# An LSTM's output gate in one VectorE operation, with the half moved to ScalarE's copies

### What is the reference?

```python
def step(carry, x_t):
    x = x_t
    for l, (w_ih, w_hh, bias) in enumerate(layer_params):
        h, c = carry[l]
        gates = x @ w_ih.T + h @ w_hh.T + bias
        i_g, f_g, g_g, o_g = jnp.split(gates, 4, axis=-1)
        i_g, f_g = jnp.exp(i_g), jnp.exp(f_g)
        g_g, o_g = jnp.tanh(g_g), jax.nn.sigmoid(o_g)
        c = f_g * c + i_g * g_g
        h = o_g * jnp.tanh(c)
        new_carry.append((h, c))
        x = h
```

### What was edited?

The output gate's tanh is no longer turned into a sigmoid. The `tensor_scalar` that did so goes; one `scalar_tensor_tensor` forms (tanh + 1) * tanh(cell), which is twice the state. The two copies of the turned state, which ScalarE made before as well, scale by 0.5. The counts of the `cell_part` semaphore follow, two increments a step in place of three.

```diff
@@ keep_state0
-                e.activation(h0T[:, t % 2], ps[:, 2, 0:P].rearrange("p (c b) -> p c b", c=DC), ACT.Identity
+                e.activation(h0T[:, t % 2], ps[:, 2, 0:P].rearrange("p (c b) -> p c b", c=DC), ACT.Identity, scale=0.5
                              ).then_inc(hT_ready[0], 1)
@@ keep_state1
-                             ACT.Identity).then_inc(hT_ready[1], 1)
+                             ACT.Identity, scale=0.5).then_inc(hT_ready[1], 1)
@@ lstm_cell
-                e.wait_ge(cell_part[l], n * 3 - 1)
+                e.wait_ge(cell_part[l], n * 2)
                 e.tensor_tensor(cst[:, l], ltmp[:, l, 0], ltmp[:, l, 1], ALU.add).then_inc(l_cell[l], 1)
                 e.wait_ge(l_act[l], n * 3)
-
-                e.tensor_scalar(ltmp[:, l, 2], act[:, l, 384:512], 0.5, 0.5, ALU.mult, ALU.add).then_inc(cell_part[l], 1)
                 e.wait_ge(l_tanh[l], n)
-                e.wait_ge(cell_part[l], n * 3)
-                e.tensor_tensor(hrow[:, l], ltmp[:, l, 2], ltmp[:, l, 3], ALU.mult).then_inc(l_h[l], 1)
+
+                e.scalar_tensor_tensor(hrow[:, l], act[:, l, 384:512], 1.0, ltmp[:, l, 3], ALU.add, ALU.mult
+                                       ).then_inc(l_h[l], 1)
```

### What does the profiler show before the change?

How to read it: one execution, slowest core, us unless ns; L and a number is a source line. 1 busy time by engine, 2 the same in 40 slices (tenths; PEclk the granted TensorE clock), 3 DMA queues, 4 the chain that set the end, 5 groups by cost and what they waited for, 6 DMA issues and landing times.

```text
span 518.6 us, 5640 instructions
## 1 busy us (share of the span) xinstructions
PE 460.6 (89%) x1936; PEld 296.7 (57%) x1936; DVE 407.8 (79%) x750; ACT 173.7 (33%) x368; POOL 204.9 (40%) x198
## 2 busy tenths in 40 slices
PE   4899999999869798995998689999988998889886
PEld 3778888888734355784776223333323334767654
DVE  2479999699858895998768276888888885799983
ACT  0123432232310411244100235565564564422111
POOL 0445555257330372188402333333234321443441
PEclk9999999999998898798689799999999999998989
DMA  8999997660293000001000000000000000000000
GB/s 318 424 420 422 422 420 308 243 244 1 78 444 132 0 3 0 0 1 40 0 2 0 0 0 2 1 1 0 3 0 2 0 2 0 1 0 20 12 20 30
DMA packets 8139, 52.08 MB, mean 100 GB/s; under 512 B 936, under 2 KB 1968, under 8 KB 2992
## 3 DMA queue, kind: packets, MB, share of 16 engines
q1 hardware_dynamic: 8112, 51.74, 24.7%
HBM read 50.69 MB, written 1.05 MB: 100 GB/s over the span
## 4 chain that ended last, share of the span: by engine, by line
PE 45%; DVE 34%; ACT 6%; POOL 5%; DMA 5%; issue 4%; SPq 1%; DVEq 0%; ACTq 0%; POOLq 0%
PE ps L1331 17%; PE ps L1295 12%; PE ps L1394 7%; PE ps L1478 6%; DMA arena<-in_x 5%; DVE bst L841 3%; DVE pooled L1129 2%; DVE pooled L1131 2%; DVE attw L1124 2%; DVE h L1058 2%; POOL rs L390 2%; DVE cst L1133 2%; ACT pooled L699 2%; DVE xn L871 1%; DVE hrow L1139 1%
## 5 line engine op out<-in xcount | busy, mean ns | idle before, releaser
L1331 PE MATMUL ps<-arena 128*128 128x256 f32 x512 | 114.0, 384 | 9.4 <-DMA arena<-in_x 9.3
L1331 PEld LDWEIGHTS ps<-arena 128*128 128x128 f32 x512 | 98.1, 192 | 24.4 <-DMA arena<-in_x 11.0
L398 POOL TENSOR_TENSOR arena<-arena,pooled 128x2048 f32<-128x2048 f32 x16 | 58.9, 3684 | 64.7 <-DVE pooled L928 64.7
L1478 PE MATMUL ps<-arena,h0T 128*64 128x512 f32 x248 | 59.9, 605 | 1.0 <-ACT h0T L704 0.9
L615 ACT ACTIVATE arena<-arena 128x2048 f32<-128x2048 f32 x16 | 30.6, 1911 | 89.2 <-POOL arena L398 89.2
L923 DVE TENSOR_REDUCE pooled<-arena 128x128 f32<-128x2048 f32 x16 | 36.4, 2277 | 19.3 <-DMA arena<-in_xg 19.3
L1394 PE MATMUL ps<-high,x_high_low 128*128 128x512 f32 x128 | 41.5, 443 | 1.4 <-DVE h L1058 1.4
L926 DVE TENSOR_REDUCE pooled<-arena 128x128 f32<-128x2048 f32 x16 | 36.4, 2275 | 4.2 <-PE ps L1295 4.2
L935 DVE TENSOR_REDUCE pooled<-arena 128x128 f32<-128x2048 f32 x16 | 36.3, 2276 | 1.4 <-ACT arena L615 1.4
L1478 PEld LDWEIGHTS ps<-arena,h0T 128*64 128x64 f32 x248 | 16.4, 138 | 32.0 <-issue 23.8
L1559 PE MATMUL ps<-gu_parts,xq_parts 128*128 128x512 f32 (+1 forms) x144 | 33.9, 391 | 0.2 <-DVE arena L1194 0.2
(11 more groups left out here) (178 smaller groups left out, 793.0 us busy)
## 6 DMA issues: line engine op xcount, KB each, us to landing
arena<-in_xg SPq DMA_DIRECT2D x16, 1024.0 KB, 15.6
arena<-in_x SPq DMA_DIRECT2D x15, 1024.0 KB, 13.7
arena<-in_lstm_w SPq DMA_DIRECT2D x1, 4096.0 KB, 22.5
arena<-in_convw SPq DMA_DIRECT2D x3, 1024.0 KB, 17.1
arena<-in_experts SPq DMA_DIRECT2D x1, 2048.0 KB, 9.0
arena<-in_w_gu SPq DMA_DIRECT2D x1, 1408.0 KB, 11.6
params<-in_params SPq DMA_DIRECT2D x1, 1038.0 KB, 26.1
arena<-in_convw SPq DMA_DIRECT2D x2, 512.0 KB, 6.2
```

Source lines behind the costliest of these rows:

```text
L398: pool.tensor_tensor(xg[n % XG], xg[n % XG], bc(mean[:, c % 2, cc * CR + r0:cc * CR + r0 + P].unsqueeze(2), [P, P, BS]), ALU.subtract).the ...
L1331: ins = e.matmul(ps[:, 2 * (c % 2) + o, 0:CR], convw[:, k, cc, o * P:(o + 1) * P], xin[:, k // 4, k % 4, cc], start=(k == 0 and cc == 0), ...
L1478: ins = e.matmul(ps[u * SEQ:(u + 1) * SEQ, bank], src[:, cc], lstm_w[:, w, cc, u], start=(start and cc == 0), stop=(stop and cc == DC - 1))
```

### How long did it take before?

| what | value |
|---|---|
| profiled execution, its own time | 520.45 us |
| its span | 518.6 us |
| PE busy (whole span) | 460.6 us, 89% |
| DVE busy (whole span) | 407.8 us, 79% |
| ACT busy (whole span) | 173.7 us, 33% |
| 290 to 442 us (the LSTM): PE, DVE, ACT, POOL busy | 140.99, 113.82, 80.11, 50.08 us of 152 |
| granted TensorE clock in that stretch | 0.98 |
| chain that ended last, whole span | PE 45%, DVE 34%, ACT 6%, POOL 5% |

### What happened to the run time?

The kernel now needs 0.61% more time.

The changed kernel takes 525.09 us (median of 8 runs, 524.18 to 526.09) against 521.13 us of the kernel before beside it (8 runs, 519.18 to 523.29): a ratio of 1.0061 with a 95% interval of 1.0038 to 1.0084. It is slower by about 0.6%, some 3 us by this ratio; the two medians lie 4.0 us apart. The profiled execution took 526.09 us, its span is 524.3 us.

A forecast was written before the change was run, and what follows sets the result against it. In the 152 us LSTM stretch it took TensorE as busy for 141 us, with a serial chain per state through the tanh and product. Sum: 522.69 - 0.3 = 522.4 us, 8 in 10 between 521.0 and 523.8.

The forecast's parts named there:

- one wait fewer ahead of the product: LSTM, VectorE's product per state: some hundredths of a microsecond less each, estimated gain 0.3 us where TensorE is not the limit.
- in the shadow of ScalarE's tanh of the cell: LSTM: removing 32 tensor_scalar operations frees 7.0 us of VectorE busy time, almost none of it waited for.
- added 0.22 us per state to VectorE's idle time: LSTM, before the output product: VectorE would wait 0.47 us in place of 0.25 for the same tanh.
- The merged operation costs no more than the product: LSTM, VectorE: merged operation expected above 197 ns and near the replaced product's 0.29 us, no difference taken.
- the scale in the copies: ScalarE's copies of the turned state: constant scale costs nothing, as tanh with a scale takes 294 ns, as without.
- The way to be slower that was named: LSTM: merged operation meets GpSimd's work like L1131, 441 ns against 325; 3.7 us more, 526.4 us; slower given 0.14.

### Why was the prediction wrong?

The main cause of the slower time is the order of two semaphore waits ahead of the output-gate operation, not the arithmetic that was changed. With the change as made the kernel is 0.6% slower (525.09 us against 521.13, ratio 1.0061). The changed kernel with only these two waits written in the other order takes 521.69 us, ratio 1.0006 (0.9986 to 1.0026) to the kernel before. The kernel before, with its own two waits swapped and nothing else, takes 523.79 us, ratio 1.0052 (1.0029 to 1.0075).

**The step that failed.** The prediction said that one wait fewer ahead of the product might give some hundredths of a microsecond per state, an estimate of 0.3 us in all; it was the only term of its sum. The number of waits ahead of the operation did not fall, it stayed at two: the gate's wait, which used to stand ahead of the removed tensor_scalar, moved to the merged operation when the wait for the sigmoid's result went. Of two waits, the trace shows one as an instruction of the sequencer ahead of the operation. Before, this was the wait for the sigmoid's result, over at least 0.14 us before the tanh ended; in the changed kernel it is the wait for the tanh, which ends last. Then the chain after the tanh has a sequencer instruction of 0.02 us and 0.04 us of issue before the operation, and the operation starts 0.102 us behind the tanh instead of 0.032 us. The chain that ended last passes through this link in 24 of the 32 states, 1.7 us at 0.07 us each; the LSTM grew by 1.2 us (means of three profiled executions each), and what became of the other 0.5 us was not looked into. The sign of the term was wrong, and it is the term that decided.

This is how the Trainium skill, "Perfetto Trace Analysis", section "Per-engine timelines", draws it: an instruction of the engine is decoded and pushed into a queue where it waits, while one that only the sequencer handles keeps the sequencer from decoding the next until its wait has ended. The trace agrees, with 0.07 us as the price here; that section gives no figure for it.

**The term that was missing.** The other part of the loss, 1.8 us, lies in the feed-forward stage after the LSTM, where nothing was changed: 80.3 to 81.0 us in the three profiled executions with the late start (two of the changed kernel, one of the kernel before with its waits swapped), 78.3 to 79.4 us in the three with the early one, at a granted TensorE clock of 0.94 against 0.95 to 0.96. TensorE spent 10.2 us of it at the lower clock level against 6.8 us, which by an estimate is worth 1.7 us. The prediction had no term for it. With the waits in the better order the time is back at that of the kernel before, this part included, but why the late start goes with a slower clock there is open.

**What was right.** The removed tensor_scalar had run in the shadow of ScalarE's tanh of the cell, so its 7.0 us were worth nothing that could be measured: with the waits in the better order the changed kernel takes what the kernel before takes, within 0.2% or so. One size in that reading was off, without a price: the prediction added 0.22 us per state to VectorE's idle time ahead of the output operation, but that time grew by only 0.14 us per state (12.3 us in all with the waits in the better order, against 7.9), since the tensor_scalar had started some 0.08 us before the operation ahead of it ended. The merged operation costs no more than the product (318 ns against 325 on average), and the scale in the copies nothing (262 ns against 263). The way to be slower that was named, the merged operation meeting GpSimd's work at 441 ns each, didn't happen. The price of 522.4 us would have fitted the change with its waits in the better order, at 521.69 us, but that does not confirm the gain of 0.3 us: the kernel before, forecast from at 522.69 us (3 runs), took 521.7 us beside that run (31 runs).

### What carries over to other kernels?

When a change moves or removes a semaphore wait, look at which of the remaining waits becomes an instruction of its own, and write the waits so that the one that ends last goes with the operation: here the first wait written went with the operation and the second became the instruction, and the difference was 0.07 us per operation, on the chain that ended last in 24 of 32. An operation in the shadow of another engine's work gave nothing here when it went, but the waits around it can still cost. In the chain of waits, a sequencer link between the releaser and the operation is the sign to look for.

### What was not expected of the hardware?

A wait that ends last as an instruction of the sequencer makes the next VectorE operation start 0.102 us after its releaser's end, against 0.032 us where the operation carries the wait; this held for a plain product and for the merged operation alike, with a spread of under 0.01 us over the 32 states of each profiled execution. And a loss of 1.2 us in the LSTM came with a further 1.8 us in a later stage at a lower granted clock, in three profiled executions of three; what ties the two together is open.
